# A second group of a split output projection, with two low tiles by GpSimd, and another order of low tiles in grouped attention

**Profiler page.** How to read it: one execution, slowest core, us unless ns; L and a number is a source line. 1 busy time by engine, 2 the same in 40 slices (tenths; PEclk the granted TensorE clock), 3 DMA queues, 4 the chain that set the end, 5 groups by cost and what they waited for, 6 DMA issues and landing times.

```text
span 358.1 us, 5132 instructions
## 1 busy us (share of the span) xinstructions
PE 323.7 (90%) x1944; PEld 214.5 (60%) x1944; DVE 268.1 (75%) x369; ACT 205.4 (57%) x402; POOL 108.7 (30%) x75
## 2 busy tenths in 40 slices
PE   0697999999789999999899898999999999898996
PEld 0344564654456566667548776785343777777794
DVE  1877787768788999999594998995423898875381
ACT  1984644168999999997425735651024566451250
POOL 2510100042987999999200020202000110400000
PEclk9999999999999999999999999999999999999999
DMA  6999999945003021363579696789999993000001
GB/s 238 424 423 417 422 319 420 385 158 195 12 0 118 2 71 49 118 240 117 165 285 372 254 422 263 282 348 373 417 425 357 428 419 137 4 2 0 0 2 59
DMA packets 12966, 81.85 MB, mean 229 GB/s; under 512 B 2109, under 2 KB 2365, under 8 KB 3661
## 3 DMA queue, kind: packets, MB, share of 16 engines
q1 hardware_dynamic: 11614, 78.23, 55.9%
q10 hardware_dynamic: 1296, 3.22, 2.6%
q0 software_dynamic: 32, 0.07, 0.1%
HBM read 80.86 MB, written 0.52 MB: 227 GB/s over the span
## 4 chain that ended last, share of the span: by engine, by line
PE 44%; DVE 16%; ACT 2%; issue 2%; POOL 1%; DVEq 0%
PE psum L1012 8%; PE psum L1304 8%; PE psum L1019 4%; PE psum L1189 4%; PE psum L1149 4%; DVE rounded L1752 4%; PE psum L1224 3%; PE psum L1073 3%; PE psum L969 2%; PE psum L1423 2%; PE psum L1458 2%; DVE arena L1690 1%; DVE arena_halves L1760 1%; PE psum L1439 1%; PE psum L1447 1%
## 5 line engine op out<-in xcount | busy, mean ns | idle before, releaser
L800 ACT ACTIVATE arena<-arena 128x126 f32<-128x126 f32 x256 | 75.9, 392 | 0.3 <-DVE plain L1690 0.3
L635 POOL TENSOR_TENSOR arena<-arena 128x1024 f32<-128x1024 f32 x21 | 49.7, 2377 | 11.8 <-DVE arena L1690 10.7
L1690 DVE TENSOR_TENSOR_SCAN arena<-arena,psum 128x1024 f32<-128x1024 f32 x22 | 49.7, 2275 | 1.7 <-PE psum L1149 1.3
L1073 PE MATMUL psum<-ring,hT 128*128 128x512 f32 x104 | 50.2, 605 | 0.8 <-ACT hT L701 0.8
L574 POOL TENSOR_TENSOR small<-small 128x1 f32<-128x1 f32 x6 | 9.6, 1607 | 135.0 <-DVE small L1507 129.4
L1752 DVE TENSOR_TENSOR rounded<-ring,rounded 128x2048 fp32r<-128x2048 f32 x16 | 36.5, 2286 | 15.0 <-ACT rounded L827 15.0
L827 ACT ACTIVATE rounded<-ring 128x2048 fp32r<-128x2048 f32 x16 | 30.6, 1913 | 17.5 <-PE psum L1019 9.5
L1189 PEld LDWEIGHTS psum<-ident,arena 128*128 128x128 f32 x256 | 28.9, 141 | 12.5 <-issue 12.1
L1189 PE MATMUL psum<-ident,arena 128*128 128x128 f32 x256 | 33.6, 275 | 0.0
L1149 PE MATMUL psum<-rounded 64*128 64x512 f32 x192 | 30.9, 426 | 1.7 <-DVE arena L1690 1.0
L1073 PEld LDWEIGHTS psum<-ring,hT 128*128 128x128 f32 x104 | 17.8, 190 | 17.6 <-issue 16.4
(11 more groups left out here) (238 smaller groups left out, 574.9 us busy)
## 6 DMA issues: line engine op xcount, KB each, us to landing
ring<-in_w_in SPq DMA_DIRECT2D x16, 1024.0 KB, 15.2
ring<-in_ctx SPq DMA_DIRECT2D x13, 1024.0 KB, 10.2
ring<-in_w_out SPq DMA_DIRECT2D x8, 1024.0 KB, 5.1
ring<-in_ctx_t SPq DMA_DIRECT2D x7, 1024.0 KB, 5.6
ring<-in_w_base SPq DMA_DIRECT2D x4, 1024.0 KB, 4.9
ring<-in_x_wk SPq DMA_DIRECT2D x4, 1024.0 KB, 10.2
ring<-in_a_wo SPq DMA_DIRECT2D x4, 1024.0 KB, 11.8
ring<-in_x_wq SPq DMA_DIRECT2D x3, 1024.0 KB, 9.0
```

The lines of the kernel that those rows point to most:

```text
L635: pool.tensor_tensor(product[s % STATES].rearrange("p (n b t) -> p b n t", n=HN, b=B), state[s % STATES].rearrange("p (b n t) -> p b n t", ...
L800: last = act.activation(to, of, ACT.Exp, scale=a_par[:, k, state_no:state_no + 1])
L1073: last = pe.matmul(psum[:, proj_bank(j), :], hT[:, k, :], slot(w_in + u)[:, k % UK, :], **at)
L1690: dve.tensor_tensor_scan(state[s % STATES], dA[:, s % 3, :], psum[:, p:p + 2, :].rearrange("p a b -> p (a b)"), 0.0, ALU.mult, ALU.add).th ...
```

**Old kernel.**

- median of 3 runs: 360.2 us (359.96 to 360.26)
- profiled execution: its own time, and its span: 359.97 us, 358.1 us
- busy share of the span: TensorE, VectorE, ScalarE, GpSimd: 90%, 75%, 57%, 30%
- granted TensorE clock: full in all 40 slices
- a high tile by ScalarE (L827), a low tile by VectorE (L1752): 1913 ns, 2286 ns
- from 180.8 to 198.9 us: TensorE, VectorE, GpSimd busy; DMA share: 18.10, 12.49, 0.00 us; 0.79
- from 245.3 to 278.2 us: TensorE, VectorE busy; DMA share: 31.98, 13.67 us; 0.97
- from 278.2 to 302.1 us: TensorE, VectorE, ScalarE busy; DMA share: 22.01, 22.48, 16.36 us; 0.86

**Computes.**

```python
x = x + quantized_matmul(layernorm(x), ctx)
x = x + state_space_block(layernorm(x))       # ... ends with: return (y * silu(gate)) @ W_out.T
x = x + base_linear_and_lora_experts(layernorm(x))
x = x + cross_attention(layernorm(x), ctx)
x = x + grouped_attention(layernorm(x))
x = x + permuted_block_mlp(layernorm(x))

def grouped_attention(X):                     # 32 query heads, 8 key and value heads, dh = 32
    Q = apply_rope((X @ Wq).reshape(Bs, Ts, H, dh))
    K = apply_rope((X @ Wk).reshape(Bs, Ts, Hkv, dh))
    V = (X @ Wv).reshape(Bs, Ts, Hkv, dh)
    ...
    scores = jnp.einsum('bkgtd,bksd->bkgts', Qh, Kh) / jnp.sqrt(jnp.float32(dh))
    attn = jax.nn.softmax(jnp.where(causal, scores, -jnp.inf), axis=-1)
    out = jnp.einsum('bkgts,bksd->bkgtd', attn, Vh)
    return out.reshape(Bs, Ts, C) @ Wo
```

**Change tried.**

`GATE_HALF` goes from 2 to 1: group 1 of the output projection is split as groups 2 and 3 are, in both halves of the columns. The units of the projection are ordered by half, not by group. The subtractions for the low left tiles of groups 1 and 2 are GpSimd's, that of group 3 stays with VectorE. VectorE's first two low tiles stand ahead of the skip and the copy of y that they stood behind. Since two units more are split, every later unit has an index higher by two, and so takes another of the three pairs of tiles; the hunks that only renumber are left out below.

In grouped attention (units 18 to 23 now), ScalarE makes all four high query tiles ahead of the key copies, and VectorE makes the first three low query tiles ahead of the first rotation (one before). TensorE multiplies the first unit of the second query half ahead of the key transposes, and turns the first queries inside the last unit. The low tile of the second unit of the output weights (25) is made in two halves among the work on the probabilities; it stood ahead of the scores.

```diff
--- before.py
+++ after.py
@@ -53,7 +53,7 @@
 DU_AT = (4, 10, 16)
 GATE_AT = (8, 13, 19, 30)
 GATE_TILE_AT = (2, 4, 6, 8, 10, 12, 14, 16, 18, 20, 21, 22, 24, 25, 26, 27)
-GATE_HALF = 2
+GATE_HALF = 1
 
 NE, RANK = 8, 16
 LORA_SCALE = 2.0
@@ -73,7 +73,7 @@
 
     units = [("ctx", i) for i in range(8)]
     units += [("w_in", i) for i in range(16)]
-    units += [("w_out", i) for i in (0, 4, 1, 5, 2, 3, 6, 7)]
+    units += [("w_out", i) for i in (0, 4, 1, 2, 3, 5, 6, 7)]
     units += [("w_base", i) for i in range(4)]
     units += [("x_wq", i) for i in range(4)]
 
@@ -441,9 +441,8 @@
         for u in range(2 * NB):
             uses((u_unit_low, U_SPLIT.index(u) + 1) if u in U_SPLIT else (proj_psum, u // 2 + 1) if u % 2 else None)
         uses(None, None)
-        uses(None, None)
         for nh in range(2):
-            uses(None, (y_psum, nh + 1), split=True)
+            uses(None, None, (y_psum, nh + 1), split=True)
         uses(None, None, None, None, split=True)
         uses(None, (xq_psum, 1), None, (xq_psum, 2), split=True)
         uses(None, None, (xk_psum, 1), (xk_psum, 2), split=True)
@@ -642,6 +641,12 @@
                 if s in Z_AT:
                     time_by_u(2 + Z_AT.index(s))
 
+            for g in range(GATE_HALF, 3):
+                pool.wait_ge(sg_high_ready, g - GATE_HALF + 1)
+                v = slice(GD * g, GD * g + GD)
+                pool.tensor_tensor(sg_low[:, v, :], sg[:, v, :], sg_high[:, v, :].bitcast(F32), ALU.subtract).then_inc(
+                    sg_low_ready, 1)
+
             rstd_of(2)
             rstd_of(3)
 
@@ -853,7 +858,8 @@
             act.wait_ge(dbu_ready, 4 * GD)
             act.wait_ge(product_ready, STEPS - 2)
             high(0)
-            gated_high(GATE_HALF)
+            gated_high(1)
+            gated_high(2)
             act.wait_ge(gated, NB)
             act.dma_start(permi, dram["perm_row"].to_broadcast([P, D])).then_inc(perm_in, 16)
             act.dma_start(perm_coli, dram["perm_col"]).then_inc(perm_in, 16)
@@ -861,8 +867,10 @@
             act.wait_ge(product_ready, STEPS - 1)
             act.dma_start(bk, dram["bk"].to_broadcast([P, D])).then_inc(bias_in, 16)
             high(1)
+            act.wait_ge(reduced, STEPS)
+            high(2)
             gated_high(3)
-            for m in range(2, 7):
+            for m in range(3, 9):
                 high(m)
 
 
...
@@ -905,12 +913,13 @@
             act.activation(probT[:, 0:4, :], psum[:, 4, :], ACT.Copy).then_inc(probT_lo, 1)
 
 
-            high(16)
-            high(17)
-            left_high(hT_psum, 8)
             high(18)
             high(19)
+            left_high(hT_psum, 8)
             high(20)
+            high(21)
+            high(22)
+            high(23)
 
             act.wait_ge(krot_ready, 1)
             act.wait_ge(rstd_ready, 5)
@@ -924,12 +933,12 @@
                 to = vdup[rows, b, :].rearrange("p (h d) -> p h d", h=HKV)
                 act.activation(to[:, :, 0:DH], psum[rows, 0, 256:512].rearrange("p (h d) -> p h d", h=HKV),
                                ACT.Copy, scale=rstd[rows, 4:5]).then_inc(v_ready, 1)
-            high(21)
+            high(24)
             for n in range(2):
                 act.wait_ge(akT_psum, n + 1)
                 act.activation(akT[:, 4 * n:4 * n + 4, :], psum[:, 4 + n, :], ACT.Copy).then_inc(akT_ready, 1)
+            high(25)
             for n in range(2):
-                high(22 + n)
                 act.wait_ge(aqT_psum, n + 1)
                 act.activation(aqT[:, 4 * n:4 * n + 4, :], psum[:, 6 - 2 * n, :], ACT.Copy).then_inc(aqT_ready, 1)
             for r in range(GQ):
@@ -938,9 +947,9 @@
                 if r % 2:
                     act.wait_ge(apT_psum, r)
                     act.activation(aprobT[:, 4 * r - 4:4 * r, :], psum[:, 3 + r, :], ACT.Copy).then_inc(apT_even, 1)
-            high(24)
+            high(26)
             left_high(attnT_psum, 2)
-            high(25)
+            high(27)
 
 
             left_high(hT_psum, 10)
@@ -1239,19 +1248,16 @@
             output(1, 3)
             fold_y(STEPS // QUAD - 1)
             for nh in range(2):
-                for k in range(GD, 2 * GD):
-                    output(nh, k)
-            for nh in range(2):
                 for g in range(GATE_HALF, NG):
                     pe.wait_ge(sg_low_ready, g - GATE_HALF + 1)
-                    split_products(4 + nh, lambda a, k: (sg_low if a else sg_high)[:, k, :], 2 * nh + g - GATE_HALF, GD * g,
+                    split_products(4 + nh, lambda a, k: (sg_low if a else sg_high)[:, k, :], 3 * nh + g - GATE_HALF, GD * g,
                                    False, g == NG - 1, y_psum if g == NG - 1 else unit_used)
 
 
             idle_products(6, 4)
             transpose_h(2)
             for kh in range(2):
-                split_products(0, left_half, 4 + kh, UK * kh, kh == 0, False, unit_used, fresh=(hs_high, hs_low, kh + 1))
+                split_products(0, left_half, 6 + kh, UK * kh, kh == 0, False, unit_used, fresh=(hs_high, hs_low, kh + 1))
             pe.wait_ge(rank_in, 32)
             pe.wait_ge(hT_sum, 2)
             for k in range(KT):
...
@@ -1325,17 +1331,20 @@
 
             idle_products(5, 5)
             transpose_h(4)
-            split_products(0, left_half, 16, 0, True, False, unit_used, fresh=(hs_high, hs_low, 5))
-            split_products(0, left_half, 17, 4, False, True, kv_psum, fresh=(hs_high, hs_low, 6))
-            split_products(1, left_half, 18, 0, True, False, unit_used)
-            split_products(1, left_half, 19, 4, False, True, aq_psum)
+            split_products(0, left_half, 18, 0, True, False, unit_used, fresh=(hs_high, hs_low, 5))
+            split_products(0, left_half, 19, 4, False, True, kv_psum, fresh=(hs_high, hs_low, 6))
+            split_products(1, left_half, 20, 0, True, False, unit_used)
+            split_products(1, left_half, 21, 4, False, True, aq_psum)
+            split_products(7, left_half, 22, 0, True, False, unit_used)
             pe.wait_ge(krep_ready, 1)
             transpose4(4, krep.rearrange("p g r d -> p (g r d)"), 0, akT_psum)
             transpose4(5, krep.rearrange("p g r d -> p (g r d)"), UN, akT_psum)
-            split_products(7, left_half, 20, 0, True, False, unit_used)
-            pe.wait_ge(qrot_ready, 1)
-            transpose4(6, qrot, 0, aqT_psum)
-            split_products(7, left_half, 21, 4, False, True, aq_psum)
+
+            def turn_first_query():
+                pe.wait_ge(qrot_ready, 1)
+                transpose4(6, qrot, 0, aqT_psum)
+
+            split_products(7, left_half, 23, 4, False, True, aq_psum, hook=turn_first_query)
             pe.wait_ge(akT_ready, 2)
             pe.wait_ge(v_ready, 3)
 
...
@@ -1724,6 +1733,7 @@
             def gated_low(g):
 
                 dve.wait_ge(sg_high_ready, g - GATE_HALF + 1)
+                dve.wait_ge(sg_low_ready, g - GATE_HALF)
                 v = slice(GD * g, GD * g + GD)
                 dve.tensor_tensor(sg_low[:, v, :], sg[:, v, :], sg_high[:, v, :].bitcast(F32), ALU.subtract).then_inc(
                     sg_low_ready, 1)
@@ -1762,18 +1772,17 @@
                 if part:
                     last.then_inc(unit_low, 1)
 
+            low(0)
             skip_y(STEPS // QUAD - 2)
             gate_y(STEPS // QUAD - 2)
+            low(1)
             copy_y(STEPS // QUAD - 1)
-            low(0)
-            gated_low(GATE_HALF)
             skip_y(STEPS // QUAD - 1)
             gate_y(STEPS // QUAD - 1)
-            low(1)
+            low(2)
             gated_low(3)
-            low(2)
-            low(3)
-            low(4)
+            for m in range(3, 7):
+                low(m)
             dve.wait_ge(y_psum, 1)
             add_to_x(0, 4)
             dve.wait_ge(y_psum, 2)
...
@@ -1895,22 +1904,20 @@
                 step(dve.tensor_tensor(s[:, :, hd:], v[:, :, 0:hd], wide(sinf[:, hd:], heads), ALU.mult))
                 dve.tensor_tensor(to.rearrange("p (h d) -> p h d", h=heads), c, s, ALU.add).then_inc(signal, 1)
 
-            low(19)
+            low(21)
             dve.wait_ge(tables_in, 16)
             dve.wait_ge(kv_psum, 1)
             rotate(psum[:, 0, 0:HKV * DH], HKV, krot, krot_ready)
             dve.wait_ge(krot_ready, 1)
+            low(22)
+            low(23)
             for n in range(2):
                 if n:
-                    low(21)
-                    low(22)
-                else:
-                    low(20)
+                    low(24)
                 dve.wait_ge(aq_psum, n + 1)
                 if n:
                     dve.wait_ge(qrot_ready, 1)
                 rotate(psum[:, 7 if n else 1, :], H // 2, qrot[:, halves(n)], qrot_ready)
-            low(23)
             dve.wait_ge(rstd_ready, 5)
             step(dve.tensor_scalar(a_scale, rstd[:, 4:5], ASCALE, None, ALU.mult))
             for r in range(GQ):
@@ -1944,13 +1951,15 @@
```

(78 more changed lines are left out.)

**Forecast.** The prediction took TensorE to set the pace at the end of the output projection. 360.2 us less 1.3 (projection) and 0.7 (grouped attention) gave 358.2 us; it predicted 358.3 us, range 357.4 to 359.5.

**Effect.** New time over old: 0.998, so close to no change.

| | before | with the change |
|---|---|---|
| median time (lowest to highest) | 360.19 us (359.96 to 360.43, 16 runs) | 359.43 us (359.12 to 360.10, 16 runs) |
| ratio, 95% interval | | 0.998 (0.9973 to 0.9987) |
| profiled execution: time, span | 359.97, 358.1 us | 359.43, 357.2 us |
| VectorE, GpSimd busy over the span | 268.1, 108.7 us | 273.4, 114.2 us |

What follows compares the result with a forecast made beforehand.

Steps and rivals of the forecast that it cites:

- Two split units in place of eight direct products: End of the output projection, on TensorE: 5.58 us replaces 6.87 us, 1.29 us shorter if high and low tiles arrive in time.
- The fold of y is not held: Output projection: two 2.28 us low tiles delay VectorE's last copy of y about 0.8 us; TensorE is busy until 180.6 us.
- Attention: Grouped attention: second rotation 0.4 us and first score reduction 0.9 us earlier, 0.2 us lost at later divides; gain 0.7 us.
- The strongest way to slower: Grouped attention: late key copies and first rotation make TensorE wait over 2 us; about 361.0 us, slower given 0.06.
- The loads between the two places: Between projection and grouped attention: loads with busy share 0.97 from 245 to 278 us might hold part of the gain back.
- the prediction's sum: Whole kernel: 1.3 us from the projection and 0.7 us from grouped attention, taking 360.2 us to 358.2 us.

**Why the forecast had the direction and not the size.**

**The main cause.** GpSimd's two low tiles slow VectorE, the slowed VectorE brings the last copy of y late, and TensorE, which sets the pace there, starts its split units 0.6 us late. With the two tiles made by VectorE the span fell from 357.2 to 356.7 us (358.48 us of time), and the projection gained the whole 1.29 us; with them left on GpSimd but the copy moved ahead of VectorE's second low tile the span was 356.8 us, against 357.4 us for the change on the same chip. With VectorE making the tiles and GpSimd two subtractions whose result nobody uses, the kernel took 0.56 us longer than without those two; there TensorE waited for a low left tile that VectorE made late.

**Two split units in place of eight direct products: right.** They were priced at 5.58 us against 6.87 us. With the change each unit took 2.79 us, back to back, all the way to the end of the projection, and no high or low weight tile was late. The 1.29 us between the two prices is what the projection gained once nothing slowed VectorE.

**"The fold of y is not held": wrong, the step that failed.** The fold is TensorE's last work on y ahead of the split units, and it needs VectorE's copy of y. The prediction put the two low tiles at 2.28 us each and the copy 0.8 us later than before, in front of the 180.6 us at which TensorE comes to need it. The idle time of 3.26 us that it cites gives 1.30 us for two such tiles; the 0.8 us needs a second wait of the kernel before, ahead of the skip:

```profile
174.60 0.60 DVE L1713 SCALAR_TENSOR_TENSOR arena<-arena,small,psum 128x128 f32<-128x128 f32 x2 [0.53 <-PE psum L1199]
```

That delay was not what failed: with VectorE making the left tiles, the copy was only 0.43 us later than before (179.55 against 178.93 us, less 0.19 us at the last scan), and it was done 0.66 us ahead of the fold. With the change it came 1.20 us later than that. What failed is the price of the conflict. The prediction costed VectorE's operations at the lengths they had alone, and gave GpSimd's tiles no price at all because GpSimd was idle there. VectorE's low tile took 3.03 us and the gating multiplication 0.86 us instead of 0.42, together 1.19 us more. The slack of 0.66 us took up about half of that and TensorE paid the rest: the projection gained 0.65 us and not 1.29 us.

**How the two engines share.** The intervals are those of taking turns, not of both running slower. GpSimd's two tiles with the change (nanoseconds: shortest, median, longest; start of the first and the last):

```profile
L647 POOL TENSOR_TENSOR arena_halves<-arena,arena_halves x2: 2250/2782/3313, 172.9 to 175.1; 128x512 fp32r<-128x512 f32 x2
```

A GpSimd subtraction of the same shape, but with a broadcast second input (the row maxima from the scores, later in the kernel), takes 1.04 us. The first tile begins at 172.85 us while VectorE multiplies until 173.97 us, and ends at 175.10: 1.13 us after that. VectorE's low tile begins at 174.22, 0.88 us ahead of that end, and takes 0.75 us too long. GpSimd's second tile begins at 175.10, VectorE's ends at 177.25, GpSimd's ends 1.13 us later at 178.38. The operation of VectorE with one input in PSUM kept its length (0.59 us). The useless subtractions, which are shorter, show the same: their two ends come 0.89 and 0.90 us after the ends of VectorE's operations, and VectorE's low tile and gating multiplication lose 0.51 and 0.20 us. In all four cases VectorE loses 0.13 to 0.15 us less than GpSimd's instruction still had to run when VectorE's began. The Trainium skill, page "SBUF — State Buffer", section "SBUF: two separate sides", says that a VectorE instruction with two inputs in SBUF and a GpSimd instruction that reads SBUF need the same pair of ports, that whichever starts first has it for the whole instruction, and that the other blocks. The trace agrees, with the starts and ends above.

**Attention, right in kind, too large by 0.3 us.** The prediction took one low tile off VectorE ahead of the scores and had the first score step 0.9 us earlier, 0.2 us given back later. The second rotation did begin 0.45 us earlier, and with it the scores. But the first score step gained 0.56 us: the prediction took the first row group of the scores to be there 0.4 us after they start, and VectorE, now waiting for it, began 0.79 us after their start (304.47 against 303.68 us). It was 0.90 us before the change (305.45 against 304.55), so the low tile had held the step by 0.1 us, not by 0.5. Of the 0.56 us, 0.16 us was given back: the whole part gained 0.40 us, and 0.34 us when run alone. By the rows, most of what was given back is the same conflict once more. The first half of the moved low tile starts at 310.60 us beside a GpSimd subtraction that runs from 310.16 to 311.20 us, and takes 1.69 us where the second half takes 1.22 us. VectorE has no gap left from there to its subtraction for the attention output. That subtraction starts 0.84 us earlier than before (315.21 against 316.05 us), although its input from ScalarE is 0.97 us earlier (314.45 against 315.42 us), and TensorE's next transposes are 0.84 us earlier too (317.32 against 318.16 us). By these rows a first half of 1.22 us would have kept the 0.13 us; no run tested that.

**The strongest way to slower did not come.** The prediction's slower case was that late key copies and a late first rotation make TensorE wait over 2 us. TensorE waited 0.20 us for a low tile at 293.07 us, and turned the keys without a wait.

**The loads between the two places: no effect.** They might have held part of the gain back. The changed kernel's lead of 0.42 us on the clock of the trace was the same before and after these stages, in the last of which the transfers are busy for 0.96 of the time.

**Outside the span.** 0.3 us of the gain in the span (1.0 to 1.1 us) is not in the time: the changed kernel's executions end 2.12 to 2.23 us above their span, those of the kernel before 1.84 to 1.94 us. This was not forecast and its cause is open. With the attention part alone it ranged from 1.75 to 2.13 us, so it is not a constant of each kernel either. The account: 2.0 us by the prediction's sum, less 0.64 for the late copy, less 0.3 for the scores, less 0.3 outside the span, leaves 0.76 us.

**What to carry to other kernels.**

Work given to an idle GpSimd is not free when VectorE is at work on two operands in SBUF at the same time: price both at their turn, one after the other, and see whose wait ends on the critical engine. An operation on which the critical engine waits (here a copy of 0.41 us) goes ahead of long tiles that are only needed later; moving it was worth 0.6 us with nothing made faster. Where an engine is taken off a path, read when its next input is really there, from a row in which it waited for that input.

**What the runs showed of the hardware.**

- GpSimd subtractions of 128x512 elements took 2.25 and 3.31 us beside VectorE's, each ending 1.13 us after VectorE's operation, and VectorE lost 0.75 us on a tile of 2.28 us; two useless ones made the kernel 0.56 us slower. One that started ahead of VectorE's took its usual 1.04 us, and VectorE lost 0.47 us on a half tile of 1.22 us.
- The difference between time and span went with the kernel in most cases: 2.12 to 2.23 us for the change in two sets of 16 and 11 executions, 1.78 to 1.85 us for the two kernels in which VectorE makes the tiles. With the attention part alone it spread from 1.75 to 2.13 us.
- Many executions, of the kernel before too, have a mean granted clock of 0.995 and not 1.0. In the profiled execution with the change it was 0.50 from 96 to 98 us (1.2 and not 2.4 GHz), after TensorE had been busy for 2.20 of the 4 us up to 96 us, and long ahead of what the change touches. The profiled execution of the kernel before had full clock throughout; the other six had such a stretch and reached the last scan 0.19 to 0.33 us later.
